# Expert 0's weights: from a cast through DRAM to a casting load straight into SBUF

## The diff under test

Expert 0 is no longer cast into DRAM. GpSimd itself loads both of its float32 matrices with a casting DMA into SBUF, at the place in the order where SyncE issued its load. The casts of experts 1 to 5 take the first five of the six slots.

```diff
-    casts = [("cast", e_, w_, q) for e_ in range(NB) for w_ in range(2) for q in range(4)]
+    casts = [("cast", e_, w_, q) for e_ in range(1, NB) for w_ in range(2) for q in range(4)]
     for s in range(NG):
         put(s, "t1", [[x] for x in t1_steps(s)])
         if s >= 1:
             put(s, "t2", [[x] for x in t2_steps(s - 1)])
-            if s <= NB:
+            if s < NB:
                 put(s, "c", [[x] for x in casts[8 * (s - 1):8 * s]])
...
@@ gpsimd
+            elif step == ("load", 0):
+                w.wait_ge(*attention_done())
+                for w_, src in enumerate((dwe1, dwe2)):
+                    e.dma_start(out=ew[0][:, 8192 * w_:8192 * w_ + 8192].rearrange("p (k f) -> p k f", k=8),
+                                in_=by_rows(src[0, :, :])).then_inc(s_ew[w_], 16)
             elif n == "gather":
...
@@ sync
-            elif n == "load":
+            elif n == "load" and a[0]:
                 (e_,) = a
                 w.wait_ge(s_cast[e_], 128)
                 w.wait_ge(*attention_done())
-                if e_ >= 1:
-                    w.wait_ge(*fill("tr2", NT - 1))
-                    w.wait_ge(*x2_stored(NT - 2))
-                    w.wait_ge(*x2_stored(NT - 1))
+                w.wait_ge(*fill("tr2", NT - 1))
+                w.wait_ge(*x2_stored(NT - 2))
+                w.wait_ge(*x2_stored(NT - 1))
```

## The computation

```python
x = x + attn(layernorm(x))     # q, k, v per head; decayed scores; group norm;
                               # (silu(x w1) + norm) w2
x = x + ffn(layernorm(x))
def ffn(xf):                   # n = 2048 tokens, D = F = 1024, E = 8, K = 2
    probs = softmax(xf @ router_w)
    topw, topi = top_k(probs, 2)
    combine = zeros(n, E).at[arange(n)[:, None], topi].add(topw)
    h  = silu(einsum('nd,edf->nef', xf, w1))
    ye = einsum('nef,efd->ned', h, w2)
    routed = einsum('ne,ned->nd', combine, ye)
    gate, up = split(xf @ shared_gate_up)
    shared = silu(gate) * up @ shared_down
    return routed + sigmoid(xf @ shared_gate_w) * shared
```

## The kernel as it stood

| what | value |
|---|---|
| time, median of 3 runs | 749.01 us (747.76 to 757.35) |
| profiled execution, its own time | 743.81 us |
| its span, slowest core | 742.3 us (728.3 to 742.3) |
| PE busy | 660.3 us, 89% of the span |
| DVE / ACT / POOL busy | 336.9 / 279.4 / 239.1 us |
| chain that ended last | PE 58%, DMA 23%, issue 6%, ACT 6% |
| q0 (software) | 64.02 MB, 62.9% of 16 engines' span |
| q1 (hardware) | 65.14 MB, 31.2% |
| casts into wbd | 48 issues, 512 KB each, first at 33.0 us, last at 321.2 us, median 72.4 us to landing |
| loads from wbd | 12 issues, 2048 KB each, first at 379.1 us, median 25.0 us to landing |

### Profiler output for the unedited kernel

One profiled execution on the slowest core, in us unless ns is written; L12 is line 12 of the kernel. 1 busy time (PEld: TensorE's weight loads), 2 busy tenths in 40 slices (PEclk: granted clock), 3 DMA queues, 4 the chain that ended last, 5 costly groups with the idle time before them and its releaser, 6 DMA issues.

```text
span 742.3 us, 15911 instructions; the slowest of 8 cores (728.3 to 742.3 us)
## 1 busy us (share of the span) xinstructions
PE 660.3 (89%) x5697; PEld 448.0 (60%) x5736; DVE 336.9 (45%) x904; ACT 279.4 (38%) x482; POOL 239.1 (32%) x225
## 2 busy tenths in 40 slices
PE   2479899999999997899987887999999999898995
PEld 2355685766767766668564465665757475646562
DVE  3647767867767676657665642100101031233100
ACT  2463733626517354253140301333333333323342
POOL 1343511524245223221240233343433333330403
PEclk9998999999999999999998998999999999999998
DMA  8999999999999999999997568699999999999618
GB/s 191 221 217 162 181 157 109 149 148 153 153 118 142 129 141 163 96 110 158 97 139 212 141 177 262 217 176 270 187 283 219 269 228 249 259 240 287 102 34 132
DMA packets 48677, 131.35 MB, mean 177 GB/s; under 512 B 6976, under 2 KB 7360, under 8 KB 48592
## 3 DMA queue, kind: packets, MB, share of 16 engines
q0 software_dynamic: 27984, 64.02, 62.9%
q1 hardware_dynamic: 20176, 65.14, 31.2%
q10 hardware_dynamic: 432, 1.08, 0.5%
HBM read 132.96 MB, written 58.11 MB: 257 GB/s over the span
## 4 chain that ended last, share of the span: by engine, by line
PE 58%; DMA 23%; issue 6%; ACT 6%; DVE 4%; POOL 1%; SPq 1%; DVEq 0%; POOLq 0%; ACTq 0%
PE P L713 12%; PE P L729 11%; DMA stage<-wl 11%; PE P L677 11%; PE P L633 6%; DMA xr<-x 6%; DMA out<-xr 5%; PE P L518 5%; PE P L689 4%; PE P L700 2%; PE P L739 1%; ACT sq L1087 1%; PE P L548 1%; DMA xs<-x2rd,meta 1%; PE P L622 1%
## 5 line engine op out<-in xcount | busy, mean ns | idle before, releaser
L713 PE MATMUL P<-xst,ew 128*128 128x288 bf16 x1024 | 136.8, 290 | 7.3 <-DVE xst L1016 7.2
L677 PE MATMUL P<-x2T,wgu_sb 128*128 128x256 bf16 x1024 | 120.6, 278 | 8.0 <-issue 7.1
L713 PEld LDWEIGHTS P<-xst,ew 128*128 128x128 bf16 x1024 | 98.7, 99 | 36.7 <-issue 11.7
L677 PEld LDWEIGHTS P<-x2T,wgu_sb 128*128 128x128 bf16 x1024 | 99.6, 99 | 24.7 <-issue 10.3
L729 PE MATMUL P<-ew,hT 128*128 128x512 bf16 x496 | 109.8, 379 | 1.6 <-DVE xst L1016 0.7
L1149 ACT ACTIVATE hT<-P 128x288 bf16<-128x288 f32 x128 | 50.8, 413 | 101.0 <-PE P L713 93.1
L1016 DVE COPY xst<-P 128x1024 bf16<-128x1024 bf16 (+1 forms) x40 | 25.4, 636 | 139.5 <-PE P L700 139.5
L1218 POOL TENSOR_TENSOR rstd<-gtmp,mhalf 128x16 bf16<-128x16 f32 x16 | 46.8, 2926 | 123.5 <-DVE gtmp L840 123.5
L1263 POOL DMA_INDIRECT out<-yb,meta x32 | 51.4, 1605 | 108.0 <-ACT yb L1160 102.7
L729 PEld LDWEIGHTS P<-ew,hT 128*128 128x128 bf16 x512 | 50.0, 98 | 59.8 <-issue 1.1
L1160 ACT ACTIVATE yb<-P,meta 128x512 f32<-128x512 f32 x64 | 44.0, 688 | 70.0 <-PE P L729 68.2
(11 more groups left out here) (136 smaller groups left out, 857.2 us busy)
## 6 DMA issues: line engine op xcount, KB each, us to landing
wbd<-we POOLq DMA_DIRECT2D x48, 512.0 KB, 72.4
ew<-wbd SPq DMA_DIRECT2D x12, 2048.0 KB, 25.0
stage<-wl SPq DMA_DIRECT2D x16, 1024.0 KB, 25.7
xr<-x SPq DMA_DIRECT2D x16, 512.0 KB, 16.0
out<-xr SPq DMA_DIRECT2D x16, 512.0 KB, 19.6
wgu_sb<-wgu POOLq DMA_DIRECT2D x1, 4096.0 KB, 59.8
x2rd<-x SPq DMA_DIRECT2D x16, 256.0 KB
w1a_sb<-w1a POOLq DMA_DIRECT2D x1, 2048.0 KB, 28.6
```

Of the source, the lines that this page charges most:

```text
L677: mm = e.matmul(bank[:, GT * j:GT * j + GT], wgu[:, 2048 * k + col:2048 * k + col + 128], x2T[g % 2][:, GT * k:GT * k + GT], start=(k == 0 ...
L713: mm = e.matmul(bank[:, 0:HC], ew[e_ % 3][:, 1024 * k + 128 * f_:1024 * k + 128 * f_ + 128], xst[e_ % 2][:, CAP * k + HC * c:CAP * k + HC ...
```

## Expected

The prediction took the chain to run mostly over TensorE in the attention, then from about 430 to 454 us through last scatters, list load and first gather. 749 minus 2.5 plus 1.5 gave about 748 us, range 740 to 758.

## Measured

Change in run time: +0.68%.

The changed kernel takes 752.23 us against 746.71 us before (medians of 20 runs each): the ratio is 1.0068, 95% interval 1.0042 to 1.0094, some 5 us slower. The ratio leaves out the runs in which one die ran at a lower clock or that lay over 1.5% above the fastest, so it is not quite the quotient of the medians. The forecast was 748 us, next to no change.

What follows compares the result with a forecast made beforehand.

Steps and rivals of the forecast that it cites:

- Dropping eight casts gains 2 to 3 us in the attention: Attention from 250 us on: removing eight 512 KB casts leaves the sixth slot without any; 2 to 3 us gained as likely.
- The 3.5 us that the forecast started from: Attention: the same step took 52.6 us with casts, 49.1 us without new ones; 3.5 us taken as the most gained.
- Expert 0's load takes 40 to 57 us, and its weights are no wait: Casting load behind scatters ending at 385.5 us: first matrix by about 414 us, needed at 454.0, whole load between 426 and 443.
- The last place scatters queue behind expert 0's load: Before expert 0's layer one, on the software queue: delay from none to about 9 us, 1 to 2 us likely.
- the sum had 1.5 us: Whole kernel: 749 minus 2.5 for the attention, plus 1.5 for the delayed scatters, about 748 us.
- The strongest way to slower: Before expert 0: expert 1's load on the other queue shares 16 engines with the half-landed second matrix; scatters 20 us late, 766 us.

## Looking back

### Why the prediction was wrong

The time of 752.23 us lies inside the forecast range of 740 to 758 us, but the change was forecast to do next to nothing and made the kernel slower by 0.68%.

The main cause of the 0.68% is that expert 1's load was pushed into the time of the last place scatters and slowed them. Expert 0's load was a 4 MB bfloat16 copy and became a casting load that holds the 16 DMA engines longer: its second half landed 29.7 to 33.4 us after its issue, the copy's 14.3 to 19.8 us in a kernel with the casts dropped and the old load kept. It also starts later, at 384.8 us in the mean of the cores and at 379.4 us before. The last stores of x2, which expert 1's load waits for, share the engines with it: on the slowest core expert 1's load follows their issue by 7.1 us instead of 1.8 us. That load then ran beside the last place scatters, and the load of the expert lists behind them came 8.0 us after the last scatter's issue instead of 4.1 us, in the mean of the cores. TensorE has little other work there (busy for 2.57 and then 1.01 us in two stretches of 5 us), so the wait delays all experts. With expert 1's load alone put behind the last output stores, and the casting load kept, that stretch fell to 2.4 us and the ratio to before from 1.0068 to 0.9965. The same move in the kernel before gave 0.9987 (0.9949 to 1.0025), so it is hardly a gain of the move as such.

Point by point:

- *Dropping eight casts gains 2 to 3 us in the attention.* The size came out, with some luck, and the place did not. With the casts dropped and the old load kept the kernel took 743.24 us, ratio 0.9961 (0.9932 to 0.999), about 2.9 us gained. The 3.5 us that the forecast started from compared a step with casts to one said to be without new ones, but a cast was issued in that one too (the last, at 321.2 us), and casts took a median 72.4 us to land, so neither step was free of them. The end of the attention did not come earlier: 379.1 us before, 378.1 us after, 381.3 us with only the casts dropped, one execution each. Behind it, up to the last scatter's issue, 51.1 us became 48.3 us after and 48.6 us with only the casts dropped. That this is the gain is likely and not shown: with the casts kept and only expert 1's load moved it was 49.5 us.
- *Expert 0's load takes 40 to 57 us, and its weights are no wait.* It took 32.5 us to the second landing on the slowest core, less than forecast; no row had given the 40 us. That the weights themselves are in time held: they landed at 425.7 us, the first matmul that needs them came at 458.85 us.
- *The last place scatters queue behind expert 0's load, on its own queue, at a cost of 1 to 2 us.* This is the step that failed, in mechanism and size. On the slowest core the load had landed before the last four scatters were issued, and with the load left on that queue, and only expert 1's load out of the way, the stretch behind the last scatter was 2.4 us. The scatters were slowed by another load, on the other queue, that expert 0's load had pushed into their time. From the last scatter's issue to the list load the cores lost 3.9 us against before, and 4.8 us against the kernel with only the casts dropped (3.2 to 8.0 us). The move of expert 0's load as a whole costs 1.0068 / 0.9961, 1.07% or 8.0 us, where the sum had 1.5 us.
- *The strongest way to slower: expert 1's load comes in while the rest of expert 0's load is still landing, and the scatters land 20 us late.* This was near to what happened: expert 1's load was issued at 421.2 us, 4.5 us before the second matrix landed. Its 20 us were too many and its weight too small. The forecast asked when the weights arrive, not which transfers the longer load would push, and into whose time.

What stays open: no run separates the later start of expert 0's load from its longer duration; both push expert 1's load. Of the profiled difference from the attention's end to the kernel's end against the kernel with only the casts dropped (351.3 to 360.9 us, 9.6 us), 4.8 us is the stretch behind the last scatter, 1.0 us lies between list load and first expert matmul, and 4.2 us behind that matmul; 0.3 us is gained ahead of the scatter. Of the 4.2 us, 3.0 us are in experts 5 and 6, where TensorE waits for staged weights; the cores of one kernel differ by more, and no run took that apart.

### What to carry to other kernels

A transfer that nobody waits for still takes part of the 16 engines from those that somebody waits for: before moving a load, list what else is issued while it runs, on every queue, and which of these the chain of waits goes through. Here, taking work out of a full but hidden DMA stretch gained 0.39%, and putting the same bytes written, as a longer load, into a stretch whose chain runs through small scatters cost 1.07%. Where a bulk load is wanted much later than a list or a gather, try it behind them: here that took the ratio from 1.0068 to 0.9965 (0.992 to 1.0009, so no gain on the kernel before is shown) without touching expert 0's load.

### What the runs showed of the hardware

A casting load of 4 MB from DRAM into SBUF took longer than a plain bfloat16 copy that writes the same bytes: 25.1 to 33.4 us from the issue of the second half to its landing, over two kernels and four cores of each, against 14.3 to 19.8 us for the copy over eight cores. On one core, at nearly full DMA engines, the casting load wrote 131 to 162 GB/s in one execution and 197 to 208 GB/s in another, the copy 195 to 285 GB/s. From the issue of a small scatter to the next step it took 2.2 to 2.8 us on nearly idle engines and 6.2 to 9.3 us with a bulk load on another queue beside it.

The clock fell in the wait. Core 6 after the change, stretches around the first expert matmul at 458.85 us (columns: stretch, PE busy and count, granted clock, DMA share, GB/s):

```profile
445.00:450.00 5.00, 2.57 (x12) 1.00 0.88 257
450.00:455.00 5.00, 1.01 (x8) 0.55 0.98 298
455.00:460.00 5.00, 3.18 (x22) 0.50 0.52 163
460.00:465.00 5.00, 5.00 (x30) 0.58 0.88 254
```

After a stretch with TensorE busy for 1.01 of 5 us the granted clock is at 0.50, the lower level (1.2 of 2.4 GHz), and the first expert matmuls run there. This explains little of the loss, since the clock fell in the kernel before too: on core 6 it was 0.61 and 0.70 in the stretches from 450 to 460 us, around its first expert matmul at 454.02 us. Expert 0 took 36.4 us in the mean of the cores after the change, 36.2 us before, 36.1 us with expert 1's load put behind, and 35.3 us with only the casts dropped.
